# A recommendation tower: the prologue's index columns, gathers, stores and first loads in another order

### Which function is being tuned?

```python
e = jnp.stack([tbl_0[ids[:, 0]], ..., tbl_39[ids[:, 39]]], axis=1)        # (512, 40, 32)
h0 = relu(einsum('bid,bjd,ijs->bsd', x, x, W0) + b0[None, :, None])       # x = e, s = 128
next_hidden, direct0 = (h0[:, :64, :], h0[:, 64:, :])
direct1 = relu(einsum('bid,bjd,ijs->bsd', x, next_hidden, W1) + b1[None, :, None])
z = sum(concatenate([direct0, direct1], axis=1), axis=-1)                 # (512, 192)
h = concatenate([z, dense_ctx], axis=1)
h = maximum(h @ W_top1 + b_top1, 0.0)
h = maximum(h @ W_top2 + b_top2, 0.0)
y = h @ W_top3
```

### Which lines change?

The first ten index columns (chunks 0 and 1) are loaded and added alone, the other 150 behind them. The prologue's gathers take their indices from `idx` directly instead of through the copied `idx_slot`. The stores of chunks 0 to 4 are issued from ScalarE's queue, at set places in its prologue, instead of SyncE's. `s0` has a semaphore for each half, and `r0` is loaded between the halves. SyncE loads `x1` of chunk 0 ahead of the layer-0 operands of chunk 2, and issues the top layers' weights behind `sync_body(0)`. ScalarE and VectorE do the products of chunk 0 ahead of the split of the layer-0 weights, and TensorE waits in the prologue for the unsplit weights alone.

```diff
+EARLY = 2 * GATHERS
+PRE_CHUNKS = 6
...
-            if s["n"] == 0:
-                act.wait_ge((x1_loaded if s["layer"] == 1 else s0_loaded)[q], 16 * (1 if s["layer"] == 1 else 4) * (cit + 1))
+            if s["layer"] == 0:
+                act.wait_ge(s0_loaded[s["n"]][q], 16 * len(PARTS0) * (cit + 1))
+            elif s["n"] == 0:
+                act.wait_ge(x1_loaded[q], 16 * (cit + 1))
...
-            pool.wait_ge(idx_copied, 2 * cit + (q + 1))
+            pool.wait_ge(idx_copied, 2 * cit + (q + 1 - PRE_CHUNKS))
-        def fetch_rows(q, g):
+        def gather(q, g, index):
...
-        def store_fields(cit, q):
-            sp = nc.sync
+        def store_fields(sp, cit, q):
...
+        def load_s0(cit, q, s):
+            chunk = scratch(fields, cit, q, EXT)
+            for first, n in PARTS0:
+                at = chunk[4 - 4 * s + first:4 - 4 * s + first + n, :]
+                nc.sync.dma_start(s0[first * BLOCKS:(first + n) * BLOCKS, q, s * COLS:(s + 1) * COLS],
+                                  at.unsqueeze(1).broadcast_to([n, BLOCKS, COLS])).then_inc(s0_loaded[s][q], 16)
...
         def load_layer0(cit, q):
-            for s in range(2):
-                for first, n in PARTS0:
-                    at = chunk[4 - 4 * s + first:4 - 4 * s + first + n, :]
-                    sp.dma_start(s0[first * BLOCKS:(first + n) * BLOCKS, q, s * COLS:(s + 1) * COLS],
-                                 at.unsqueeze(1).broadcast_to([n, BLOCKS, COLS])).then_inc(s0_loaded[q], 16)
+            load_s0(cit, q, 0)
             for first, n in PARTS0:
...
+            load_s0(cit, q, 1)
...
         def _(sp):
-            sp.dma_start(idx_raw[:, :], idx_in).then_inc(idx_loaded, 16)
-            sp.dma_start(idx_base[:, :], base_in).then_inc(idx_loaded, 16)
+            sp.dma_start(idx_raw[:, 0:EARLY], idx_in[:, 0:EARLY]).then_inc(idx_loaded, 16)
+            sp.dma_start(idx_base[:, 0:EARLY], base_in[:, 0:EARLY]).then_inc(idx_loaded, 16)
+            sp.dma_start(idx_raw[:, EARLY:], idx_in[:, EARLY:]).then_inc(rest_loaded, 16)
+            sp.dma_start(idx_base[:, EARLY:], base_in[:, EARLY:]).then_inc(rest_loaded, 16)
...
-            store_fields(0, 0)
             load_layer0(0, 0)
-            store_fields(0, 1)
             load_layer0(0, 1)
-            store_fields(1, 0)
+            load_x1(0, 0)
             load_layer0(1, 0)
-            load_x1(0, 0)
             spread_hidden(0, 0)
-            store_fields(1, 1)
             load_layer0(1, 1)
-            store_fields(2, 0)
+            sync_body(0)
             sp.wait_ge(feat_clear, 1)
...
-            for it in range(BODIES):
+            for it in range(1, BODIES):
...
         def _(pool):
-            pool.tensor_tensor(idx[:, :], idx_raw[:, :], idx_base[:, :], ALU.add).then_inc(idx_ready, 1)
+            pool.tensor_tensor(idx[:, 0:EARLY], idx_raw[:, 0:EARLY], idx_base[:, 0:EARLY],
+                               ALU.add).then_inc(idx_ready, 1)
             pool.wait_ge(idx_ready, 1)
-            for cit, q in ((0, 0), (0, 1), (1, 0), (1, 1), (2, 0), (2, 1)):
-                take_indices(cit, q)
+            for c in range(PRE_CHUNKS):
+                if c == 2:
+                    pool.wait_ge(rest_loaded, 32)
+                    pool.tensor_tensor(idx[:, EARLY:], idx_raw[:, EARLY:], idx_base[:, EARLY:],
+                                       ALU.add).then_inc(idx_ready, 1)
+                    pool.wait_ge(idx_ready, 2)
+                cit, q = half(0, c)
+                need(pool, stored[q], 32 * cit)
                 for g in range(GATHERS):
-                    fetch_rows(q, g)
+                    gather(q, g, idx[:, c * GATHERS + g:c * GATHERS + g + 1])
...
             act.dma_start(raw1[:, :], w1_in).then_inc(w1_loaded, 16)
+            store_fields(act, 0, 0)
+            store_fields(act, 0, 1)
             act.wait_ge(w0_sum, 1)
+            for k in body_steps(-2):
+                copy_x(-2, k)
             act.activation(w0h[:, :, :].rearrange("p t m -> p (t m)"), raw0[:, 0:SPLIT0 * S0],
                            ACT.Copy).then_inc(w0_high, 1)
-            act.wait_ge(bias_loaded, 32)
-            for k in body_steps(-2):
-                copy_x(-2, k)
-            for k in body_steps(-1)[:2]:
-                copy_x(-1, k)
             act.wait_ge(w1_loaded, 16)
             act.activation(w1h[:, :, :].rearrange("p t m -> p (t m)"), raw1[:, 0:SPLIT1 * S1],
                            ACT.Copy).then_inc(w1_high, 1)
+            store_fields(act, 1, 0)
+            for k in body_steps(-1)[:2]:
+                copy_x(-1, k)
+            act.wait_ge(bias_loaded, 32)
             finish_layer0(0, 0, last_unit(-2, STEPS + 6))
+            store_fields(act, 1, 1)
             for k in body_steps(-1)[2:]:
                 copy_x(-1, k)
             finish_layer0(0, 1, last_unit(-1, 6))
+            store_fields(act, 2, 0)
...
         def _(dve):
+            for k in body_steps(-2):
+                multiply(-2, k, "S")
             dve.wait_ge(w0_high, 1)
...
-            for k in body_steps(-2):
-                multiply(-2, k, "S")
...
         def _(pe):
-            pe.wait_ge(w0_ready, 1)
+            pe.wait_ge(w0_sum, 1)
             for it in (-2, -1):
                 for k in body_steps(it):
                     contract(it, k)
+            pe.wait_ge(w0_ready, 1)
             pe.wait_ge(w1_ready, 1)
```

More of the change, by code:

```diff
@@ L222, in build @@
         top1 = [xr[:, 0, :], xr[:, 1, :], xr[:, 2, :], zv[:, 0, :]]
-        idx_loaded, idx_ready, idx_copied = sem("idx_loaded"), sem("idx_ready"), sem("idx_copied")
+        idx_loaded, rest_loaded, idx_ready, idx_copied = (
+            sem("idx_loaded"), sem("rest_loaded"), sem("idx_ready"), sem("idx_copied"))
         gathered, stored = sems("gathered"), sems("stored")
-        x1_loaded, s0_loaded, r0_loaded = sems("x1_loaded"), sems("s0_loaded"), sems("r0_loaded")
+        x1_loaded, r0_loaded = sems("x1_loaded"), sems("r0_loaded")
+        s0_loaded = [sems("s0_first_loaded"), sems("s0_second_loaded")]
         h_loaded = sems("h_loaded")
@@ L405, in take_indices @@
             pool.tensor_copy(idx_slot[:, q, :], idx[:, bass.ds(col, GATHERS)]).then_inc(idx_copied, 1)
-            pool.wait_ge(idx_copied, 2 * cit + (q + 1))
-        def fetch_rows(q, g):
+            pool.wait_ge(idx_copied, 2 * cit + (q + 1 - PRE_CHUNKS))
+        def gather(q, g, index):
             nc.gpsimd.indirect_dma_start(rows[:, q, g * D:(g + 1) * D], None, table,
-                                         bass.IndirectOffsetOnAxis(ap=idx_slot[:, q, g:g + 1].bitcast(u32), axis=0),
+                                         bass.IndirectOffsetOnAxis(ap=index.bitcast(u32), axis=0),
                                          ).then_inc(gathered[q], 16)
@@ L553, in pool_body @@
                         if at == r:
-                            fetch_rows((c + 6) % 2, g)
+                            gather((c + 6) % 2, g, idx_slot[:, (c + 6) % 2, g:g + 1])
         def tensor_body(it):
@@ L567, in sync_body @@
                 if exists(it, c + 5):
-                    store_fields(*half(it, c + 5))
+                    store_fields(nc.sync, *half(it, c + 5))
         block = ctx.enter_context(nc.Block())
```

### What did one profiled run look like?

The page is one execution under the profiler, slowest core; times in us unless marked ns, Lnnn a source line. Parts: engine busy times, 40 slices in busy tenths (PEclk is TensorE's granted clock), DMA queues, the critical chain, the costliest instruction groups (busy, mean ns, idle before and its releaser), DMA issues.

```text
span 743.6 us, 8487 instructions
## 1 busy us (share of the span) xinstructions
PE 691.0 (93%) x2276; PEld 432.8 (58%) x2276; DVE 612.3 (82%) x421; ACT 415.6 (56%) x548; POOL 603.2 (81%) x383
## 2 busy tenths in 40 slices
PE   0374989999999999999999999999999999999998
PEld 0121656666666666666666666666666666666664
DVE  1257479999999999999999999999999999997860
ACT  1113465666665566566666556656666655665442
POOL 5623969999999999999999999999999997666550
PEclk9986899999999999999999999999999999999999
DMA  5678999999999988888898888888889888744200
GB/s 139 179 180 200 219 218 210 202 206 208 197 205 214 211 193 189 199 191 196 196 218 201 191 191 185 199 192 200 191 191 218 207 192 191 179 100 100 56 0 1
DMA packets 78173, 133.03 MB, mean 179 GB/s; under 512 B 42238, under 2 KB 45566, under 8 KB 70094
## 3 DMA queue, kind: packets, MB, share of 16 engines
q1 hardware_dynamic: 72624, 128.06, 77.0%
q0 software_dynamic: 5120, 2.63, 2.1%
q10 hardware_dynamic: 414, 2.17, 0.9%
HBM read 95.07 MB, written 4.20 MB: 134 GB/s over the span
## 4 chain that ended last, share of the span: by engine, by line
PE 86%; POOL 5%; DMA 4%; issue 2%; SPq 2%; ACT 0%; POOLq 0%
PE acc L441 38%; PE acc L446 15%; PE acc L447 15%; PE acc L448 15%; DMA fields<-rows 3%; POOL rows L409 3%; POOL zl L397 2%; PE acc L715 1%; SPq L473 1%; DMA idx_base<-idx_base_dram 1%; DMA rows<-table_dram,idx_slot 0%; SPq L498 0%; PE xr L710 0%; PE xr L707 0%; SPq L478 0%
## 5 line engine op out<-in xcount | busy, mean ns | idle before, releaser
L397 POOL TENSOR_TENSOR zl<-z,zh 128x1024 fp32r<-128x1024 f32 x186 | 442.8, 2390 | 49.5 <-ACT zh L309 46.2
L441 PE MATMUL acc<-z,raw 128*128 128x512 f32 (+1 forms) x728 | 350.9, 603 | 37.3 <-DVE z L366 37.3
L366 DVE TENSOR_TENSOR z<-xr,h 128x2048 f32<-128x2048 f32 (+1 forms) x160 | 297.3, 1860 | 39.6 <-ACT xr L292 20.7
L309 ACT ACTIVATE zh<-z 128x1024 fp32r<-128x1024 f32 x186 | 196.8, 1058 | 149.0 <-DVE z L366 99.4
L441 PEld LDWEIGHTS acc<-z,raw 128*128 128x128 f32 (+1 forms) x728 | 139.9, 193 | 144.0 <-issue 127.7
L446 PE MATMUL acc<-zh,w1h 128*128 128x512 f32 x384 | 204.2, 532 | 12.1 <-POOL zl L397 12.1
L409 POOL DMA_INDIRECT rows<-table_dram,idx_slot x160 | 155.1, 969 | 33.1 <-issue 28.6
L366 DVE TENSOR_TENSOR z<-xr,r 120x2048 f32<-120x2048 f32 x64 | 126.5, 2015 | 38.8 <-DMA r<-fields 29.1
L447 PE MATMUL acc<-zh,w1l 128*128 128x512 f32 x384 | 153.5, 400 | 0.0
L448 PE MATMUL acc<-zl,w1h 128*128 128x512 f32 x384 | 153.1, 399 | 0.0
L446 PEld LDWEIGHTS acc<-zh,w1h 128*128 128x128 f32 x384 | 73.3, 191 | 58.2 <-issue 28.7
(11 more groups left out here) (36 smaller groups left out, 175.3 us busy)
## 6 DMA issues: line engine op xcount, KB each, us to landing
x<-fields SPq DMA_DIRECT2D x32, 1280.0 KB
h<-hd SPq DMA_DIRECT2D x128, 256.0 KB, 5.9
r<-fields SPq DMA_DIRECT2D x32, 768.0 KB
s<-fields SPq DMA_DIRECT2D x64, 192.0 KB
r<-fields SPq DMA_DIRECT2D x32, 192.0 KB
s<-fields SPq DMA_DIRECT2D x64, 48.0 KB
rows<-table_dram,idx_slot POOLq DMA_INDIRECT x160
fields<-rows SPq DMA_DIRECT2D x32, 80.0 KB
```

The source lines that it names most:

```text
L309: act.activation(zh[0:p, at, :, :], source, ACT.Copy).then_inc(high_done, 1)
L366: dve.tensor_tensor(to, x, other, ALU.mult).then_inc(mul_done, 1)
L397: pool.tensor_tensor(zl[0:p, at, :, :], z[0:p, z_slot(k, first):z_slot(k, first) + 2, :], zh[0:p, at, :, :].bitcast(f32), ALU.subtract).th ...
L441: mm = pe.matmul(acc, raw[:, place * S0:(place + 1) * S0], z[0:p, z_slot(k, b), :], start=start, stop=stop)
```

### How long did it take before?

| what | before |
|---|---|
| median of 3 runs | 746.08 us |
| profiled execution, its own time | 745.41 us |
| its span | 743.6 us |
| mean granted TensorE clock | 0.981 |
| PE busy | 691.0 us (93%) |
| DVE busy | 612.3 us (82%) |
| ACT busy | 415.6 us (56%) |
| POOL busy | 603.2 us (81%) |
| DMA | 133.03 MB, mean 179 GB/s |
| chain that ended last | PE 86%, POOL 5%, DMA 4%, issue 2%, SPq 2% |

### What was expected?

TensorE was taken to bound the loop, a chain of transfers before it setting layer 1's start: 8 us from that start (4 from layer 0 included) plus 9 from the stall, less 4 given back, net 13: 733 us, range 727 to 740.

### Did it help?

Run time went down by 0.72%.

| | before | after |
|---|---|---|
| median, lowest to highest of 4 runs each | 745.39 us, 743.97 to 746.3 | 739.79 us, 738.71 to 740.94 |
| ratio, 95% interval | | 0.9928, 0.9909 to 0.9946 |
| span of the profiled execution | 743.6 us | 739.1 us (its own time 740.94) |
| PE busy | 691.0 us | 688.7 us |
| mean granted clock | 0.981 | 0.984 |

The kernel is faster by 5.6 us in the medians (5.4 by the ratio). 733 us had been forecast, 727 to 740 as the range, and a gain of 13 us.

The account below looks back on a forecast made before the run.

Parts of the forecast that it names:

- A start 4 us earlier, from narrow index loads, no slot copies and an earlier `r0`: Start of layer 0: narrow index loads (about 2 us), no slot copies (0.3 us) and earlier `r0` bring it forward about 4 us.
- Layer 1 starting 8 us earlier, the 4 us included, near 52 us: Start of layer 1: spread of `hd` issued near 39 us instead of 44.20, `h` landing near 52 instead of 59.77 us.
- `x1` ahead, as a part of those 8 us: SyncE's prologue loads: `x1` ahead, with stores on ScalarE, helps issue the spread of `hd` earlier; counted within the 8 us.
- 9 us from the stall ahead of the first split matmul: TensorE's 10.05 us idle before that matmul: chunk 4's store goes out some 15 us earlier, so nearly all goes, 9 us.
- 4 us given back to late loads in the first chunks: First chunks of the loop: DMA already about 9 tenths busy has little to give an earlier loop, so 4 us are lost.
- The hole from 10 to 20 us can be filled: DMA engines early in the prologue: only 0.28 busy from 10 to 20 us, so that stretch can take more transfers.

### Why was the prediction wrong?

The direction was right, the size was not: 13 us had been forecast, 5.6 us came.

The main cause of the measured gain is that two moves together free GpSimd. With only the five prologue stores on ScalarE's queue and the top layers' weights loaded behind the loop's first body, the kernel took 740.53 us against 746.08 us, ratio 0.9915 (0.9898 to 0.9931); the whole change gives 0.9928 (0.9909 to 0.9946). Alone the stores gave 0.9990 and the weights 0.9969. Each is needed because GpSimd waits for two stores in turn ahead of the low parts of the products that TensorE contracts: for chunk 4's in chunk 0, which the queue of SyncE held up (GpSimd was free at 72.54 us before, at 65.47 us after), and for chunk 5's in chunk 1, which the weights delayed on its way (97.69 us before, 92.45 us after). Freeing only the first moves the stall on to the second: with the stores alone the first idle time of TensorE fell from 10.05 to 5.02 us and the second rose from 2.04 to 7.24 us. With the weights alone the second went and the first stayed, at 13.49 us.

Step by step:

- **A start 4 us earlier, from narrow index loads, no slot copies and an earlier `r0`.** It came to 1.02 us: VectorE's first product moved from 27.66 to 26.64 us. The 2 us expected of the narrow index loads rested on no row; loads of a sixteenth of the size landed only 0.5 us sooner. The first layer-0 load was issued at 17.56 instead of 17.63 us, and `r0` 1.44 us earlier.
- **Layer 1 starting 8 us earlier, the 4 us included, near 52 us.** This is the step that failed, and it makes up the miss: 60.11 us after, 59.77 us before. The spread of `hd` was expected near 39 us and went out at 43.38 us (44.20 before), because the result of chunk 0 on ScalarE stood behind a copy whose operand landed at 42.15 us. VectorE reached the first layer-1 product only after chunk 2's layer-0 product, whose operand, issued at 39.92 us, released it at 55.37 us (49.95 us before). Nor does an earlier issue make `h` land as much earlier once the DMA engines are full: with the load of `x1` put back behind chunk 2's operands, the spread went out at 41.17 us and `h` released VectorE at 58.55 us. In all nine traces with the same bytes to move, layer 1 started between 57.82 and 60.71 us; only with 1.35 MB of chunk 2's operands left out (chunk 2 then computed from wrong values) did it start at 54.47 us, and that kernel was 6.2 us faster than the change (0.9845 against 0.9928).
- **`x1` ahead, as a part of those 8 us.** I had counted the early `x1` as help, and it cost time. It is 1.28 MB that nothing needs before 59 us, and it filled engines that had room: their share from 30 to 40 us was 0.62 before, 1.05 with the change, 0.71 with this one load put back. There it delayed chunk 3's last gather (10.66 us against 5.39) and with it chunk 3's store, which landed at 59.28 us against 52.42. With the load put back the kernel took 736.87 us against 745.48 us, ratio 0.9889 (0.9864 to 0.9913), so the early `x1` cost about 2.9 us; the intervals just overlap, but all its runs lie below all of the change's.
- **9 us from the stall ahead of the first split matmul.** Nearly right in size: that matmul came 7.03 us earlier (68.17 against 75.20 us), and chunk 0 ended 8.46 us earlier (82.82 against 91.28 us), the slow clock behind the stall having gone too. Chunk 4's store went out 8.2 us earlier (56.16 against 64.39 us), not 15. It was enough, since GpSimd, held until 59.54 us by chunk 3's store, issued chunk 5's gathers until 65.47 us and then had no wait left for chunk 4's.
- **4 us given back to late loads in the first chunks.** The size was right, 4.4 us: the lead fell from 8.46 us after chunk 0 to 4.07 us after chunk 1 and stayed there. The way was another, so the size was in part luck: not products waiting for operands first of all, but GpSimd waiting 6.53 us for the store of chunk 5, which stalled TensorE for 5.26 us. And the wait is not the root. With GpSimd's indices taken two steps later that stall vanished, chunk 1 ended 7.4 us earlier, and chunks 2 and 3 gave 6.1 us of it back; the time was 739.6 us, ratio 0.9927, as with the change.
- **The hole from 10 to 20 us can be filled.** It was not: its DMA share went from 0.28 to 0.26. Nothing in the change had work for the engines before chunk 0's rows lay in HBM.

With nothing in place of the 8 us for layer 1, the forecast's own sum gives 9 less 4, 5 us. The two traces give 8.5 us of lead when chunk 0 ends, less 4.4 us: 4.1 us. The medians give 5.6 us, and the difference lies within the spread of the runs (738.71 to 740.94 us with the change).

The Trainium skill's page "DMA: Bandwidth & Descriptors", section "Issuing engines are not separate DMA queues", says that transfers issued by ScalarE, SyncE and GpSimd run on the same 16 DMA engines and interleave, so a second issuing engine saves only the time of issuing. By that rule a store on ScalarE's queue gets nothing faster on its way; what it can save here is the wait behind SyncE's program. This case agrees: with the stores alone moved, chunk 3's went out 7.7 us earlier (40.40 instead of 48.10 us) but took 17.65 us instead of 12.15, and landed only 2.2 us earlier.

Three things stay open. How much of the giveback is owed to GpSimd's order and how much to the bytes was not separated: taking the indices late and moving the top layers' weights behind the loop's eighth body gave 0.9907 (0.9887 to 0.9928), no clear difference from the change, with a new stall of 4.02 us behind chunk 6's store. The kernel with only stores and weights moved (0.9915) and the changed kernel with `x1` put back (0.9889) differ in the index loads and slots, in the order of `s0` and `r0`, in the order of products and splitting, and in the places of the stores; their intervals overlap, and which of these counts, if any, was not tried. And each account of a wait rests on one trace per kernel, where two traces of the same program differed by 3.0 us when chunk 0 ended; the steps above of 1 us or less are not clear of that.

### What carries over to other kernels?

A load moved forward into engines that still have room can fill them just when small gathers and stores need them, and it delays everything behind it; so rank each transfer by when its reader needs it, small gathers and stores above all, and load last what only the end of the kernel reads. A removed stall is worth the distance to the next one: list all the waits of an in-order engine over the next two or three periods, and forecast the lead at the last of them. A cheap gauge is the time at which each chunk ends; it shows in which chunk a lead is won and in which it is lost.

### What did the runs show of the hardware?

- The time of a small load hardly depended on its size when it started beside larger ones. The second index load took 4.70 to 4.92 us from issue to landing with 80 KB (four traces) and 4.19 to 4.53 us with 5 KB (10 of 160 columns, six traces, the other columns issued right behind).
- A store of 128 KB in pieces of 128 bytes took 1.9 to 2.5 us from the issue of its second half with the engines quiet (issued at 15.73 and landed by 17.63 us before, 15.07 and 17.56 us after). With them full chunk 3's took 12.15 and 12.82 us on SyncE's queue and 13.82 to 17.65 us on ScalarE's, but 7.66 us where 1.35 MB of other loads were left out. One store of chunk 5 took 17 us, from 75.55 to 92.45 us.
- A stall can cost more than its length. After 5.26 us of idle time TensorE's matmuls, started 0.23 us apart just before, start 0.43 us apart from 95.71 us on, at the lower of its two clocks (1.2 of 2.4 GHz; the granted clock is 0.50 from 95 to 101 us); the chain of waits has the first piece of 0.23 us again at 101.36 us. Not every stall did this: after 2.01 us of idle time before 137.05 us, in the kernel whose GpSimd takes its indices two steps later, the granted clock stayed at 1.00 from 137 to 141 us.

```profile
95.00:101.00 6.00, 5.88 (x14) 4.62 (x15) 3.20 (x2) 1.90 (x3) 5.36 (x6) 0.50 1.01 224
```

```profile
95.91 0.43 PE acc L454
...
101.36 0.23 PE acc L455
```
